# A vision tower on one core: one table of places for each token group instead of one shared table

### Which function is being tuned?

```python
x = relu(bn(A @ (x @ W0)));  x = relu(bn(A @ (x @ W1)));  x = bn(A @ (x @ W2)).mean(axis=vertices)
h = x
...
h = h + attn_ref(layernorm(h))   # layernorm, in_proj, conv over 3, silu, cumsum, gate, out_proj, layernorm, MLP
h = h + ffn_ref(layernorm(h))    # rmsnorm, rotary attention, rmsnorm, router, 8 experts
```

### What does the change do?

The shared table `PLACES`, which was laid down from a base step for each group (`places_from`, and `places_beside_gx` for group 1, which put off writes to bank 7 near the sums over x), is replaced by three written-out tables. Group 0 starts at place 6 instead of 5 and ends at 65 instead of 61; group 1 still starts at 49 and ends at 123; group 2 still starts at 90, and its `probs_1`, `copy_p1`, `values` and `divide` stand one place later, so that `probs_1` is in the tail. In all three tables `keys_a` and `keys_b` have one place, and `make_values` the next. The instructions themselves, and the table of the last group, stay. The whole diff:

```diff
--- before.py
+++ after.py
@@ -100,20 +100,45 @@
     return -(-(g + 1) * GT * P // SF)
 
 
-PLACES = dict(
-    last_layer=0, h_tokens=1, rsqrt_0=1, h_residual=2, x_rsqrt_0=2, normalise_0=3, turn_0=4, x_norm_0=4, scale_0=5,
-    mixer_in=5, copy_xc=6, convolve=6, silu_z=7, silu_xc=7, skip=7, turn_xc=8, copy_tok=9, running_sums=9, gate_y=10,
-    mixer_out=11, add_mixer=12, square_1=13, rsqrt_1=13, add_x=14, normalise_1=15, turn_1=16, scale_1=17, fc1_a=17,
-    gelu_a=18, fc1_b=19, gelu_b=20, fc2=21, add_mlp=22, square_2=23, rsqrt_2=23, x_rsqrt_2=24, normalise_2=25,
-    turn_2=26, x_norm_2=26, scale_2=27, qk_0=27, rotate_0=28, qk_1=29, rotate_1=30, fold=31, keys_a=32, keys_b=33,
-    make_values=33, copy_values=34, scores_0=34, mask_0=35, shift_0=36, scores_1=36, exp_0=37, mask_1=37, shift_1=38,
-    probs_0=38, copy_p0=39, exp_1=39, probs_1=40, copy_p1=41, values=42, divide=43, turn_y=44, copy_y=45, project=45,
-    add_attention=46, rsqrt_3=46, residual=47, scale_twice=48, turn_tokens=49, tokens_high=50, tokens_low=51,
-    router=52, logits=53, router_exp=54, first=54, second=55, gates=56)
+FIRST_GROUP = dict(
+    last_layer=6, h_tokens=9, rsqrt_0=9, h_residual=10, x_rsqrt_0=10, normalise_0=11, x_norm_0=11, turn_0=12,
+    scale_0=13, mixer_in=13, copy_xc=14, silu_z=14, convolve=14, silu_xc=15, skip=15, turn_xc=16, copy_tok=17,
+    running_sums=17, gate_y=18, mixer_out=19, add_mixer=20, square_1=21, rsqrt_1=21, add_x=22, normalise_1=23,
+    turn_1=24, scale_1=25, fc1_a=25, gelu_a=26, fc1_b=27, gelu_b=28, fc2=29, add_mlp=30, square_2=31,
+    rsqrt_2=31, x_rsqrt_2=32, normalise_2=33, x_norm_2=33, turn_2=34, scale_2=35, qk_0=35, rotate_0=36, qk_1=37,
+    rotate_1=38, fold=39, keys_a=40, keys_b=40, make_values=41, copy_values=42, scores_0=42, mask_0=43,
+    scores_1=44, shift_0=44, mask_1=45, exp_0=45, probs_0=46, shift_1=46, copy_p0=47, exp_1=47, probs_1=48,
+    copy_p1=49, values=50, divide=51, turn_y=52, copy_y=53, project=53, add_attention=54, rsqrt_3=54,
+    residual=55, scale_twice=57, turn_tokens=58, tokens_high=59, tokens_low=59, router=60, logits=61,
+    router_exp=62, first=61, second=63, gates=65)
+
+
+SECOND_GROUP = dict(
+    last_layer=49, h_tokens=50, rsqrt_0=50, h_residual=51, x_rsqrt_0=51, normalise_0=52, x_norm_0=52, turn_0=53,
+    scale_0=54, mixer_in=57, copy_xc=58, silu_z=58, convolve=58, silu_xc=59, skip=59, turn_xc=60, copy_tok=61,
+    running_sums=61, gate_y=62, mixer_out=65, add_mixer=66, square_1=67, rsqrt_1=67, add_x=68, normalise_1=69,
+    turn_1=70, scale_1=71, fc1_a=73, gelu_a=74, fc1_b=75, gelu_b=76, fc2=77, add_mlp=78, square_2=79,
+    rsqrt_2=79, x_rsqrt_2=80, normalise_2=81, x_norm_2=81, turn_2=82, scale_2=83, qk_0=83, rotate_0=84, qk_1=85,
+    rotate_1=86, fold=87, keys_a=88, keys_b=88, make_values=89, copy_values=90, scores_0=90, mask_0=94,
+    scores_1=97, shift_0=95, mask_1=98, exp_0=98, probs_0=99, shift_1=99, copy_p0=100, exp_1=100, probs_1=101,
+    copy_p1=102, values=105, divide=106, turn_y=107, copy_y=109, project=109, add_attention=110, rsqrt_3=110,
+    residual=111, scale_twice=115, turn_tokens=116, tokens_high=117, tokens_low=117, router=118, logits=119,
+    router_exp=120, first=120, second=122, gates=123)
+
+
+THIRD_GROUP = dict(
+    last_layer=90, h_tokens=91, rsqrt_0=91, h_residual=92, x_rsqrt_0=92, normalise_0=93, x_norm_0=93, turn_0=94,
+    scale_0=95, mixer_in=95, copy_xc=96, silu_z=96, convolve=96, silu_xc=97, skip=97, turn_xc=98, copy_tok=99,
+    running_sums=99, gate_y=100, mixer_out=101, add_mixer=102, square_1=103, rsqrt_1=103, add_x=104,
+    normalise_1=105, turn_1=106, scale_1=107, fc1_a=107, gelu_a=108, fc1_b=109, gelu_b=110, fc2=111,
+    add_mlp=113, square_2=114, rsqrt_2=114, x_rsqrt_2=115, normalise_2=116, x_norm_2=116, turn_2=117,
+    scale_2=118, qk_0=118, rotate_0=119, qk_1=120, rotate_1=121, fold=122, keys_a=123, keys_b=123,
+    make_values=124, copy_values=125, scores_0=125, mask_0=126, scores_1=127, shift_0=127, mask_1=128,
+    exp_0=128, probs_0=129, shift_1=129, copy_p0=130, exp_1=130)
 
 
 THIRD_TAIL = dict(
-    copy_p1=0, values=1, divide=1, turn_y=4, copy_y=4, project=6, add_attention=8, rsqrt_3=8, residual=9, scale_twice=15,
+    probs_1=0, copy_p1=1, values=2, divide=2, turn_y=4, copy_y=4, project=6, add_attention=8, rsqrt_3=8, residual=9, scale_twice=15,
     turn_tokens=17, tokens_high=17, tokens_low=18, router=20, logits=20, first=24, second=27, router_exp=42, gates=44)
 
 
@@ -132,33 +157,12 @@
                "values", "turn_y", "project", "turn_tokens", "router")
 
 
-def places_from(base):
-
-    return {name: base + at for name, at in PLACES.items()}
-
-
-def places_beside_gx(base):
-
-    out, late = {}, 0
-    for at in range(max(PLACES.values()) + 1):
-        here = [name for name, a in PLACES.items() if a == at]
-        for name in here:
-            if name not in WRITES_BANK:
-                out[name] = base + at + late
-        for name in here:
-            if name in WRITES_BANK:
-                while (base + at + late) % STEPS in (STEPS - 1, 0):
-                    late += 1
-                out[name] = base + at + late
-    return out
-
-
-def into_tail(base, tail):
-
-    return {**places_from(base), **{name: REST + at for name, at in tail.items()}}
-
-
-WHEN = (places_from(5), places_beside_gx(49), into_tail(90, THIRD_TAIL), into_tail(0, LAST))
+def in_tail(places):
+
+    return {name: REST + at for name, at in places.items()}
+
+
+WHEN = (FIRST_GROUP, SECOND_GROUP, {**THIRD_GROUP, **in_tail(THIRD_TAIL)}, in_tail(LAST))
 
 
 def last_write(g, s):
```

### Where does the old version spend its time?

One profiled execution on the slowest core, in us unless ns is written; L12 is line 12 of the kernel. 1 busy time (PEld: TensorE's weight loads), 2 busy tenths in 40 slices (PEclk: granted clock), 3 DMA queues, 4 the chain that ended last, 5 costly groups with the idle time before them and its releaser, 6 DMA issues.

```text
span 879.8 us, 17239 instructions
## 1 busy us (share of the span) xinstructions
PE 833.2 (95%) x6592; PEld 782.8 (89%) x6592; DVE 661.1 (75%) x1123; ACT 572.8 (65%) x944; POOL 477.4 (54%) x717
## 2 busy tenths in 40 slices
PE   4999999999999999999999999999999999888887
PEld 2999999999899998999989998999989988878787
DVE  5578778778887776868897776887878778565574
ACT  2567766786767667776767667767676677454442
POOL 3365556557856575557565665565745745344122
PEclk8899999999999999999999999999999999999998
DMA  3300001000101001001000010010010100000000
GB/s 109 129 13 22 16 6 22 22 11 13 23 2 22 21 3 24 16 8 23 10 13 21 3 23 18 7 23 11 14 22 2 22 14 1 1 4 7 5 4 10
DMA packets 25278, 16.21 MB, mean 18 GB/s; under 512 B 22274, under 2 KB 23924, under 8 KB 24954
## 3 DMA queue, kind: packets, MB, share of 16 engines
q1 hardware_dynamic: 25210, 15.29, 7.1%
HBM read 11.91 MB, written 3.38 MB: 17 GB/s over the span
## 4 chain that ended last, share of the span: by engine, by line
PE 79%; DVE 10%; ACT 4%; POOL 2%; issue 2%; DMA 1%; SPq 0%; POOLq 0%; DVEq 0%
PE ps L486 38%; PE ps L472 8%; PE ps L495 7%; PE ps L497 7%; PE ps L496 6%; PE ps L846 3%; PE ps L829 1%; DVE buf_r L1305 1%; DVE buf L1323 1%; PE ps L830 1%; PE ps L461 1%; POOL buf L1097 1%; PE ps L630 1%; PE ps L661 1%; DVE buf L1310 1%
## 5 line engine op out<-in xcount | busy, mean ns | idle before, releaser
L1097 POOL TENSOR_TENSOR buf<-buf,mean_a 128x300 f32<-128x300 f32 x510 | 382.0, 777 | 302.0 <-ACT buf L891 296.7
L486 PE MATMUL ps<-gcn_sb,buf 113*128 113x150 f32 x2736 | 391.1, 295 | 5.6 <-DVE buf_r L1305 4.7
L486 PEld LDWEIGHTS ps<-gcn_sb,buf 113*128 113x128 f32 x2736 | 361.0, 190 | 7.2 <-DVE buf_r L1305 6.0
L881 ACT ACTIVATE buf_r<-ps 128x450 fp32r<-128x450 f32 x342 | 185.8, 547 | 119.5 <-PE ps L486 119.3
L1305 DVE TENSOR_TENSOR buf_r<-ps,buf_r 128x450 fp32r<-128x450 f32 x342 | 210.1, 624 | 52.0 <-ACT buf_r L881 50.6
L891 ACT ACTIVATE buf<-ps,c,bn_t 128x900 f32<-128x900 f32 x171 | 188.2, 1100 | 86.8 <-PE ps L497 86.5
L1310 DVE TENSOR_SCALAR buf<-ps 113x512 f32<-113x512 f32 x171 | 117.8, 689 | 97.9 <-PE ps L472 96.6
L1323 DVE TENSOR_REDUCE buf<-buf 128x12 f32<-128x900 f32 (+1 forms) x171 | 184.7, 1080 | 7.5 <-POOL buf L1097 7.3
L495 PE MATMUL ps<-buf_r,w1g_h 128*128 128x450 f32 x342 | 142.8, 418 | 0.7 <-ACT buf L891 0.7
L497 PE MATMUL ps<-buf_r,w1g_l 128*128 128x450 f32 x342 | 125.4, 367 | 0.0
L496 PE MATMUL ps<-buf_r,w1g_h 128*128 128x450 f32 x342 | 125.1, 366 | 0.0
(11 more groups left out here) (176 smaller groups left out, 647.2 us busy)
## 6 DMA issues: line engine op xcount, KB each, us to landing
gx_rows<-gx_parts SPq DMA_DIRECT2D x22, 126.6 KB, 3.8
buf_g<-gx_rows SPq DMA_DIRECT2D x43, 63.3 KB
moe_sb<-moe SPq DMA_DIRECT2D x1, 2064.0 KB, 12.4
x_tile<-x SPq DMA_DIRECT2D x22, 84.4 KB, 3.6
buf_g<-gx_rows SPq DMA_DIRECT2D x43, 42.2 KB
tail_sb<-tail SPq DMA_DIRECT2D x1, 1269.5 KB, 7.7
buf_g<-gx_rows SPq DMA_DIRECT2D x43, 21.1 KB
gcn_sb<-gcn SPq DMA_DIRECT2D x1, 586.0 KB, 3.8
```

The lines of the kernel that those rows point to most:

```text
L486: mm = pe.matmul(g_ps[:, v, at:at + 2 * V], h1[:, par, b, :], g("mix", BR)[:, b % 2 * 2 * V:(b % 2 + 1) * 2 * V], start=(k == 0), stop=(k ...
L881: act.activation(gh[:, par, v * HALF:(v + 1) * HALF], g_ps[:, v, :], ACT.Copy).then_inc(g_high, 1)
L1097: a = pool.tensor_tensor(split(h2w[:, par, :], SF)[:, cols, :], split(h2[:, par, :], SF)[:, cols, :], mean_a[:].rearrange("p (a v) -> p a ...
```

### How fast was the old version?

| what | before |
| --- | --- |
| time, median of 3 runs | 888.55 us |
| the profiled execution: its own time / its span | 881.91 us / 879.8 us |
| TensorE busy | 833.2 us (95%) |
| VectorE busy | 661.1 us (75%) |
| ScalarE busy | 572.8 us (65%) |
| GpSimd busy | 477.4 us (54%) |
| chain that ended last: TensorE / VectorE / ScalarE / GpSimd | 79% / 10% / 4% / 2% |

### What did the forecast say?

TensorE was taken to set the pace in the frame steps, only its idle time to be won: 7.6 us of waits off, 3.9 us for key blocks and 0.3 us for the tail on, so 3.4 us off, 885.2 us, range 880 to 890.

### Did it help?

Change in run time: -1.0%.

The changed kernel took 874.57 us, the median of six runs (873.12 to 876.33), against 885.43 us for six runs of the kernel before (880.26 to 889.95). The ratio over the runs is 0.9895 (it is not the quotient of the two medians), with a 95% interval of 0.9864 to 0.9925: faster by about 1%, 10.9 us by the medians. The profiled execution took 874.94 us.

What follows compares the result with a forecast made beforehand.

Steps and rivals of the forecast that it cites:

- no change beyond half a per cent: Whole kernel: time within 0.5% of before, chance 0.48, against 0.36 faster and 0.16 slower.
- The path: Frame steps: the chain of waits runs through TensorE, its instructions are unaltered, and only its idle time can be won.
- five lines of listed waits: TensorE in the frame steps: waits of 4.7, 1.4, 1.2, 1.1 and 0.9 us, 9.3 us in all, most expected to go.
- a third of VectorE's: Mix waiting for VectorE, 4.7 us: a third, during weight preparation and group 0's start, stays; 3 us go.
- the term for the waits: TensorE's waits in the frame steps: 7.6 us off of 9.3 us listed.
- The new crowd of key blocks: ScalarE, four activations beside one step: stalls TensorE 0.9 us in groups 0 and 2, 2.1 us in group 1; 3.9 us on.
- The way to the other side: VectorE waits only move, 2.6 us go, keys cost 3.9 us, group 2's attention holds the tail 2 us: about 891.9 us.
- The tail: Tail after the frame steps: group 2's attention enters a place later, 0.3 us on.

### Why was the prediction wrong?

The forecast was 885.2 us, 880 to 890, with no change beyond half a per cent the likeliest; the measured time was 874.6 us, against 885.4 us for the kernel before beside it. Of the 10.6 us between forecast and measurement about 3.4 us are the base, 4.6 us the gain at equal clock (8.0 us instead of 3.4 us) and 2.5 us a higher granted clock, each told below.

**The main cause.** TensorE sets the pace of the frame steps, and the new tables take away stalls in which it waited for pieces of the token groups that stood ahead of the frame step's own work in the queues of VectorE and ScalarE. A step's stall is its length beyond what it takes undisturbed, 3.78 us and its matmul pieces. Over 124 of the 131 unrolled frame steps the stalls fall from 14.6 to 8.7 us in the two profiled executions. 1.7 us of those 8.7 is a stretch at 1.2 GHz in step 88, which other executions do not have there, so some 7 us are left and 7.5 us are gone. With four pieces of group 2 put back, which leaves these 124 steps as they are, the profiled execution has no such stretch, and the steps take 532.76 us against 540.25 us in the kernel before, 7.5 us less. At equal granted clock (by a straight line through 64 executions of the kernel before, which gives 885.1 us at 0.982 and 6.9 us less for each 0.010 more) the measured times differ by 8.0 us. That agreement holds for the parts too: with the new table of group 0 alone 4.0 us of stalls went and the time at equal clock fell by 5.0 us; with those of groups 0 and 2, 4.6 and 4.2 us; with those of groups 0 and 1, 7.2 and 7.7 us; with that of group 1 alone the stalls grew by 0.9 us and the time stayed (+0.1 us).

**Where the rest of the 10.9 us is.** The mean of the granted clock over the changed kernel's six runs is 0.9857, against 0.982, the median of the 64 executions of the kernel before; by the straight line through those this is worth 2.5 us. The remaining 0.3 us is that the six runs of the kernel before beside it had a median of 885.4 us, where the line has 885.1 us.

**The path was right.** The forecast took TensorE as the bound and its idle time as all that could be won; TensorE has 84% of the chain that ended last, where it had 79%.

**The step that failed: what the waits are worth.** The forecast summed five lines of listed waits to 9.3 us, let a third of VectorE's stay, took off 7.6 us, and charged 3.9 us for new stalls behind the key blocks: 3.7 us of gain in the frame steps. The gain there was 7.5 us. The stalls that went are worth about 13 us by the lengths of the steps, and those that came about 5.5 us without the stretch at 1.2 GHz. So the term for the waits was mis-sized by more than 5 us, and the smaller error of the costs, 1.6 us, took part of that back. Two things made it too small. First, 9.3 us of listed waits went and not 7.6 us: 3.6 us of the mix's waits for VectorE went, where 3 us were counted, and the sum had left out smaller lines, the largest of them this one of the kernel before (TensorE's waits, 25 to 720 us), of which 0.6 us went:

```profile
PE ps L472 <- DVE buf L1310: 1.0, 2, 0.6
```

Second, beside a listed wait a step is some 0.1 to 0.4 us longer still, as in step 62 of the kernel before, with 1.68 us of waits and 2.09 us too long, and some steps are longer with no wait listed. A likely reason is that the ends of matmuls are modelled in the profile, so that a busy TensorE can hide part of a stall; no run here shows it.

**The new crowd of key blocks was half right.** Both key halves of a group now stand beside one step, four activations on ScalarE. For these the forecast charged 3.9 us: 0.9 us each in groups 0 and 2, and 2.1 us where the sums over x wait for both key halves of group 1 at step 88. That hold came, with 1.71 us of wait and 2.0 us of step length without a fall of the clock, and with the fold and the keys moved behind the sums it was gone and the kernel took 872.2 us. In group 0 the four activations beside one step cost nothing at all. In group 2 the step has a stall of 1.1 us, but only 0.4 us with the old table of group 1; TensorE's listed wait there, 0.93 us, is for VectorE, where group 1's router now ends.

**The way to the other side came true in part.** For a time of 891.9 us the forecast named that the waits for VectorE would only move. They did so to a good half: 6.0 us of step length before, 3.4 us after, at other steps (64, 67, 115, 123). With group 1's table alone they grew, from 4.7 to 6.6 us of listed waits of the mix.

**The clock was missing from the sum.** The forecast took 888.55 us, the median of three runs, as a fixed base. The kernel before takes 880.0 to 893.5 us, and its mean granted clock goes from 0.990 to 0.970 with it. The base alone was 4.1 us too high against the median of 64 runs, 884.5 us, and 3.4 us against the line. In the frame steps the clock fell behind stalls: in one trace of the kernel before the crowded step 62 takes 5.87 us and in another 8.16 us. There TensorE waited 0.64 us longer, worked 1.68 us of 4 and then made the mix at 1.2 GHz, 1.63 us slower. The Trainium skill's page "TensorE: Matmul & The Clock Gate", section "Why this matters for your kernels", warns of idle gaps between matmul bursts for this reason. The traces agree on the direction, but the waits here, 1.22 and 1.10 us in step 62 or 1.71 us at once in step 88, are shorter than the gaps that it names, and the same wait of 1.71 us brought a mix of 3.93 us in one execution and of 2.27 us in three others. Much of the low clock lies elsewhere: from 40 to 735 us the granted clock is 1.00 in all ten traces, and from 735 us to the end, in the tail, it is 0.92 to 0.97.

**The tail** was charged 0.3 us for the later attention of group 2. That term is borne out: a wait of the experts for VectorE in the tail is 3.5 or 3.6 us in the four traces with the late places and 3.1 us in the six with the early ones. The times are too scattered to show as little: 873.5 us with the four pieces put back in the changed kernel, 885.4 us with them moved alone in the kernel before (883.9 us beside it).

**Open** is why the kernels with group 2's new table ran at a higher clock (0.985 and 0.9875, against 0.982 with the old one beside the same groups 0 or 0 and 1). The traces show where: from 735 us to the end the granted clock is 0.95 to 0.97 in the four traces with the new table and 0.92 to 0.96 in the six with the old one. With one trace of each kernel this can be chance. The four pieces at the entry of the tail are not the reason: put back, the clock stayed at 0.985.

### What carries over to other kernels?

Size what a new order of work can win by the length of the repeated step against its undisturbed length, not by the sum of listed waits. Where two chains of side work overlap, their pieces meet in one engine's queue, so tables of places must be judged together: one that is worth 2.7 us at equal clock beside its fitted neighbour was worth nothing beside the old one. And look at the granted clock of every execution before taking a median of three as the base.

### What was not expected of the hardware?

Short stalls of TensorE, 1 to 2 us long, were followed in some executions by some 3 us at 1.2 GHz and in others not. Behind the same wait of 1.71 us in step 88 the mix took 3.93 us in the changed kernel and 2.27 us with four later pieces of group 2 put back. Behind the same waits of 0.38 and 1.10 us in step 3 one trace of ten has the fall. In step 62 of the kernel before the two executions differ in the wait as well, 1.22 against 0.58 us. Over 64 executions of one program the mean granted clock goes with nearly all of a spread of 13.6 us (correlation -0.96).

VectorE let nothing pass ahead: in step 62 of the kernel before the rectification that TensorE waited for began 0.03 us after the last of 3.8 us of side work queued ahead of it. The Trainium skill's page "PSUM — Partial Sum Buffer", section "Engine vs sequencer instructions", calls the queues of ScalarE, VectorE and GpSimd strictly first in, first out; this trace agrees.
